# Full attention with each head of a group in 32 rows of its own

**Profile.** The page is one execution under the profiler, slowest core; times in us unless marked ns, Lnnn a source line. Parts: engine busy times, 40 slices in busy tenths (PEclk is TensorE's granted clock), DMA queues, the critical chain, the costliest instruction groups (busy, mean ns, idle before and its releaser), DMA issues.

```text
span 3325.6 us, 70350 instructions
## 1 busy us (share of the span) xinstructions
PE 2602.3 (78%) x22942; PEld 1691.8 (51%) x22942; DVE 1765.2 (53%) x5466; ACT 1480.1 (45%) x3114; POOL 1636.5 (49%) x1870
## 2 busy tenths in 40 slices
PE   2239967888888859942289959999999999959991
PEld 1227755666666646632278833333333333328881
DVE  4433326566555433246512248888888887732224
ACT  1213323444444423321145426667666676635450
POOL 5755554666553245557735561534436342234551
PEclk9999988999999879975599969999999999979996
DMA  7122222222221033222122221111111111012225
GB/s 161 46 60 78 80 75 81 68 72 73 71 64 55 26 99 98 78 87 89 63 73 74 73 77 37 42 50 39 54 38 44 51 33 37 20 31 69 74 75 163
DMA packets 264271, 222.58 MB, mean 67 GB/s; under 512 B 66278, under 2 KB 244460, under 8 KB 263404
## 3 DMA queue, kind: packets, MB, share of 16 engines
q1 hardware_dynamic: 229372, 146.98, 16.2%
q0 software_dynamic: 34560, 71.11, 6.6%
HBM read 114.00 MB, written 107.53 MB: 67 GB/s over the span
## 4 chain that ended last, share of the span: by engine, by line
PE 64%; DVE 10%; issue 8%; another core or an unknown queue 7%; ACT 4%; DMA 3%; SPq 3%; POOL 2%; ACTq 0%; POOLq 0%; DVEq 0%
PE PS L498 14%; PE PS L589 12%; PE PS L502 8%; PE PS L678 7%; PE PS L647 5%; PE PS L626 5%; PE PS L696 2%; PE PS L630 2%; DVE xr L1183 2%; PE PS L634 2%; ACT arena L826 2%; DVE mxs L1383 2%; PE PS L524 1%; PE PS L655 1%
## 5 line engine op out<-in xcount | busy, mean ns | idle before, releaser
L926 ACT ACTIVATE arena<-PS 128x512 f32<-128x512 f32 (+1 forms) x1344 | 698.7, 587 | 342.2 <-PE PS L647 150.6
L1069 POOL DMA_INDIRECT slot_inputs<-xs,slots x512 | 507.5, 991 | 656.5 <-DVE slots L1250 498.8
L1076 POOL DMA_INDIRECT choice_outputs<-arena x568 | 544.3, 958 | 517.1 <-DVE arena L1355 237.3
L1383 DVE TENSOR_REDUCE mxs<-PS 128x1 f32<-128x512 f32 x1024 | 652.1, 683 | 155.4 <-PE PS L626 134.3
L626 PE MATMUL PS<-w,q 96*128 96x512 f16 x1024 | 398.5, 391 | 24.1 <-DVE mxs L1383 19.4
L647 PE MATMUL PS<-q,w 100*128 100x512 f16 x1024 | 389.9, 383 | 18.1 <-ACT arena L926 18.0
L1386 DVE TENSOR_REDUCE mxs<-PS 128x2 f32<-128x320 f32 x512 | 245.0, 489 | 255.7 <-PE PS L634 193.2
L826 ACT ACTIVATE arena<-PS 128x256 f16<-128x256 f32 (+2 forms) x586 | 255.8, 446 | 267.2 <-PE PS L502 150.0
L884 ACT ACTIVATE arena<-PS,b1c 128x256 f32<-128x256 f32 x568 | 222.6, 475 | 256.3 <-PE PS L589 237.1
L1340 DVE TENSOR_TENSOR arena<-PS,arena 128x256 f16<-128x256 f32 x284 | 119.7, 421 | 407.7 <-issue 204.1
L589 PE MATMUL PS<-W,arena 128*128 x2272 | 290.5, 281 | 4.7 <-ACT arena L884 2.9
(11 more groups left out here) (180 smaller groups left out, 4082.4 us busy)
## 6 DMA issues: line engine op xcount, KB each, us to landing
arena<-slot_inputs SPq DMA_DIRECT2D x284, 129.0 KB
G<-choice_outputs SPq DMA_DIRECT2D x128, 256.0 KB
qk_parts<-qk SPq DMA_DIRECT2D x64, 256.0 KB, 2.1
q<-qk_parts SPq DMA_DIRECT2D x128, 96.0 KB
choice_outputs<-arena POOLq DMA_INDIRECT x568
slot_inputs<-xs,slots POOLq DMA_INDIRECT x512
qk_parts<-qk SPq DMA_DIRECT2D x64, 128.0 KB, 2.1
W<-qk_parts SPq DMA_DIRECT2D x128, 48.0 KB
```

Source lines behind the costliest of these rows:

```text
L926: activate(pT[:, u % PTR, 0:n], PS[:, SC0 + u % NSC[a], 0:n], ACT.Exp, scale=SCALE).then_inc(s_pe, 1)
L1069: g.indirect_dma_start(Xs, bass.IndirectOffsetOnAxis(ap=slots[:, s, c, k:k + 1], axis=0), xs[:, n % XSR, c, k], None).then_inc(s_scat[c][n ...
L1076: g.indirect_dma_start(Yt, bass.IndirectOffsetOnAxis(ap=xid[:, b % XRING, j, D:D + 1], axis=0), yb[:, b % YRING, j], None).then_inc(s_ysc[ ...
L1383: vec.tensor_reduce(mxs[:, m % 2, p % NT, QROWS + col:QROWS + col + 1], PS[:, MX0 + u % NMX], AX, ALU.max)\
```

**Timings so far.**

- median of 3 runs: 3328.71 us (3326.5 to 3328.82)
- profiled execution: 3327.68 us, span 3325.6 us
- TensorE / VectorE / ScalarE / GpSimd busy: 78% / 53% / 45% / 49%
- chain that ended last: PE 64%, DVE 10%, issue 8%, ACT 4%
- granted TensorE clock, mean: 0.906 of full speed
- median from issue to landing of a store of query or key parts: 2.1 us

**Computes.**

```python
x = x + 0.5 * _L0_ffn_ref(_layernorm(x), ...)      # 8 experts, top 2
x = x + _L0_attn_ref(_layernorm(x), ...)           # window of 32
x = x + 0.5 * _L0_ffn_ref(_layernorm(x), ...)
x = x + 0.5 * _L1_ffn_ref(_layernorm(x), ...)
x = x + _L1_attn_ref(_layernorm(x), ...)           # full attention
x = x + 0.5 * _L1_ffn_ref(_layernorm(x), ...)

def _L1_attn_ref(z, ln_w, ln_b, W_qkv, b_qkv, W_proj, b_proj):
    zn = (z - mu) / jnp.sqrt(var + 1e-05) * ln_w + ln_b
    qkv = (zn @ W_qkv + b_qkv).reshape(b, n, 3, H, DH)
    q, k, v = ...
    scores = jnp.einsum('bhqd,bhkd->bhqk', q, k) * scale
    attn = jax.nn.softmax(scores, axis=-1)
    msa = jnp.einsum('bhqk,bhkd->bhqd', attn, v)
    return z + (msa_cat @ W_proj + b_proj)
```

**Modification.** In the full attention, head j of a group now stands at rows 32j to 32j+23 of both `q3` and a key tile `k3` that holds all four heads of a group; no head needs a tile with zeros around it. Maxima are products over 24 rows, scores over 25, each with a tile position at its own rows; at each part the maxima are taken for the head `other(part)`, two away from the head of the scores. The 25th row of the keys is ones (all of `k3` is filled with ones once), that of the queries is the negated maximum. ScalarE writes the negated maxima, transposed into rows 0, 32, 64 and 96, to a new tile `nm`, and a transfer issued by SyncE moves these four rows to rows 24, 56, 88 and 120 of `q3`; the scores wait for that transfer. The maxima rows of the second group are made one step earlier. The keys have two buffers of whole sequences in place of six of half-sequence pieces. The windowed attention keeps its layout.

```diff
+MROWS = (HG - 1) * ST + 1
-        kzf = w0[:].bitcast(F16).rearrange("p (r j t) -> p r j t", r=KR, j=HG)
+        k3 = w0[:].bitcast(F16)[:, 0:2 * NG * T].rearrange("p (r g t) -> p r g t", r=2, g=NG)
+        mxa = mxs[:].rearrange("p a b c -> p (a b c)")[:, 0:2 * NG * (MROWS + NT)].rearrange("p (m g c) -> p m g c", m=2, g=NG)
+        nm = sb("nm", [P, 2, T], F16)
+        def other(part):
+            return (part + HG // 2) % HG
+
+        def moved(s, g):
+            return 16 * (s * NG // 2 + g // 2 + 1)
...
 # sync
+                pitch = ST if a else QR
-                        sp.dma_start(q3[QR * j:QR * (j + 1), n % 2], src[j]).then_inc(s_q3, 16)
+                        sp.dma_start(q3[pitch * j:pitch * j + QR, n % 2], src[j]).then_inc(s_q3, 16)
...
-                    if half == 1 and n >= 1:
+                    if half == 1 and n >= 1 and not a:
                         sp.wait_ge(s_sc, exps(a, n - 1, HALF * HG))
...
+                        dst = k3[pitch * j:pitch * j + QR, n % 2, gs] if a else kzw[QR * j:QR * (j + 1), at:at + HALF, j]
+                        sp.dma_start(dst, src[j][:, gs]).then_inc(s_k3[half], 16)
+
+                def max_rows(m, g):
+                    sp.wait_ge(s_mr, group(a, m, g))
+                    sp.dma_start(q3[QR:P:ST, m % 2, g], nm[0:MROWS:ST, g % 2]).then_inc(s_mw[g % 2], 16)
...
+                    if a and valid(t):
+                        for g in range(1, NG):
+                            max_rows(t, g)
                     if valid(t + 2):
                         parts(t + 2, 0, s_ql, s_qw, [s_q3])
                         parts(t + 2, 1, s_kl, s_kw, s_k3)
+                    if a and valid(t + 1):
+                        max_rows(t + 1, 0)
...
 # tensor
+                    row = ST * other(part)
...
-                        mm(PS[:, MX0 + u % NMX], q3[r, m % 2, g, qt * P:(qt + 1) * P], strip(a, m, g * HG + part)[r],
-                           start=True, stop=True).then_inc(s_ms, 1)
+                        r = slice(row, row + QR)
+                        mm(PS[:, MX0 + u % NMX], q3[r, m % 2, g, qt * P:(qt + 1) * P], k3[r, m % 2, g],
+                           start=True, stop=True, tile_position=(row, 0)).then_inc(s_ms, 1)
...
-                        pe.wait_ge(s_mr, group(a, s, p // HG))
+                        if full:
+                            pe.wait_ge(s_mw[p // HG % 2], moved(s, p // HG))
+                        else:
+                            pe.wait_ge(s_mr, group(a, s, p // HG))
...
-                        mm(o, strip(a, s, g * HG + part)[r, kt * P:(kt + 1) * P], q3[r, s % 2, g], start=True, stop=True)\
-                            .then_inc(s_sc, 1)
+                        r = slice(ST * part, ST * part + QR + 1)
+                        mm(o, k3[r, s % 2, g, kt * P:(kt + 1) * P], q3[r, s % 2, g], start=True, stop=True,
+                           tile_position=(ST * part, 0)).then_inc(s_sc, 1)
...
+                        if full:
+                            ins = turn(PS[0:MROWS, TB], mxa[:, m % 2, g, k:k + MROWS], P, ident[:], k * P)
...
-                    if p == 3 and valid(t):
+                    if p == (2 if full else 3) and valid(t):
                         max_rows(t, 1)
...
 # scalar
-                    if i >= 8 and i - 8 < KR and f % 2 == 0:
-                        kz = kzf if f else kzw
...
+                    if f == 2 and 0 <= i - 8 < 2:
+                        ins = copy(k3[:, i - 8], ones16[:, 0:NG].unsqueeze(2).broadcast_to([P, NG, T]))
...
+                    if full:
+                        if m * NG + g >= 2:
+                            eng.wait_ge(s_mw[g % 2], moved(m, g) - 16)
+                        copy(nm[0:MROWS, g % 2], PS[0:MROWS, TB], -1.0).then_inc(s_mr, 1)
...
 # vector
-                        col = p // NT * HG + part
-                        vec.tensor_reduce(mxs[:, m % 2, p % NT, QROWS + col:QROWS + col + 1], PS[:, MX0 + u % NMX], AX, ALU.max)\
+                        col = ST * other(part) + p % NT
+                        vec.tensor_reduce(mxa[:, m % 2, p // NT, col:col + 1], PS[:, MX0 + u % NMX], AX, ALU.max)\
                            .then_inc(s_mx, 1)
```

More of the change, by code:

```diff
@@ L262, in build @@
         s_mr = sem("neg_max_rows_ready")
+        s_mw = [sem("max_rows_moved0"), sem("max_rows_moved1")]
         s_sc = sem("scores_in_psum")
@@ L329, in second_at, with strip @@
             return (b - 4) // 6 if b % 6 == 4 and (b - 4) // 6 < len(second) else None
-        def strip(a, n, h):
-            return (kzf if a else kzw)[:, (n * NG + h // HG) % KR, h % HG]
+        def strip(n, h):
+            return kzw[:, (n * NG + h // HG) % KR, h % HG]
+        def other(part):
+            return (part + HG // 2) % HG
+        def moved(s, g):
+            return 16 * (s * NG // 2 + g // 2 + 1)
         CONSTS = 1
@@ L414, in attention @@
             def attention(a):
-                kz = kzf if a else kzw
+                pitch = ST if a else QR
                 def parts(n, part, s_lo, s_w, s_3):
@@ L444, in k_strips @@
                     at = (n * NG + half * HALF) % KR
+                    gs = slice(half * HALF, (half + 1) * HALF)
                     for j in range(HG):
-                        sp.dma_start(kz[QR * j:QR * (j + 1), at:at + HALF, j],
-                                     src[j][:, half * HALF:(half + 1) * HALF]).then_inc(s_k3[half], 16)
+                        dst = k3[pitch * j:pitch * j + QR, n % 2, gs] if a else kzw[QR * j:QR * (j + 1), at:at + HALF, j]
[3 more added lines that the diff above has]
+                    sp.dma_start(q3[QR:P:ST, m % 2, g], nm[0:MROWS:ST, g % 2]).then_inc(s_mw[g % 2], 16)
                 def window_values(n):
@@ L634, in maxima @@
                         ins = mm(o[:, i * KB + lo:(i + 1) * KB], q3[r, m % 2, p // HG, b * P:(b + 1) * P],
-                                 strip(a, m, p)[r, b * P - WIN + lo:(b + 1) * P], start=False, stop=i == 1)
+                                 strip(m, p)[r, b * P - WIN + lo:(b + 1) * P], start=False, stop=i == 1)
                     ins.then_inc(s_ms, 1)
@@ L654, in scores @@
                             c = slice(b * P, (b + 1) * P)
-                            ins = mm(o[:, c], strip(a, s, p)[r, c], q3[r, s % 2, g, c], start=False, stop=b == NT - 1)
+                            ins = mm(o[:, c], strip(s, p)[r, c], q3[r, s % 2, g, c], start=False, stop=b == NT - 1)
                     else:
@@ L661, in scores @@
                                 ins = mm(o[ST * j:ST * (j + 1), (b - 1) * WIN:b * WIN],
-                                         strip(a, s, g * HG + j)[r, b * P - WIN:b * P],
+                                         strip(s, g * HG + j)[r, b * P - WIN:b * P],
                                          q3[r, s % 2, g, b * P:b * P + WIN], start=False, stop=b == NT - 1,
@@ L713, in max_rows @@
                     for k in range(NT):
-                        ins = turn(PS[0:QROWS + HG, TB], mxs[:, m % 2, k, g * HG:g * HG + QROWS + HG], P, ident[:], k * P)
+                        if full:
+                            ins = turn(PS[0:MROWS, TB], mxa[:, m % 2, g, k:k + MROWS], P, ident[:], k * P)
+                        else:
+                            rows = mxs[:, m % 2, k, g * HG:g * HG + QROWS + HG]
+                            ins = turn(PS[0:QROWS + HG, TB], rows, P, ident[:], k * P)
                     ins.then_inc(s_mt, 1)
@@ L856, in routers @@
                         copy(big[i - 2][1][:, 0], stage[:, i - 2], WS).then_inc(s_hs, 1)
-                    if i >= 8 and i - 8 < KR and f % 2 == 0:
-                        kz = kzf if f else kzw
-                        if f == 0:
-                            eng.wait_ge(s_con, ALL_CONSTS)
-                        ins = copy(kz[:, i - 8], kpat[:].unsqueeze(2).broadcast_to([P, HG, kz.shape[3]]))
+                    if f == 0 and 0 <= i - 8 < KR:
+                        eng.wait_ge(s_con, ALL_CONSTS)
+                        ins = copy(kzw[:, i - 8], kpat[:].unsqueeze(2).broadcast_to([P, HG, T]))
                         if i - 8 == KR - 1:
+                            ins.then_inc(s_kz, 1)
+                    if f == 2 and 0 <= i - 8 < 2:
+                        ins = copy(k3[:, i - 8], ones16[:, 0:NG].unsqueeze(2).broadcast_to([P, NG, T]))
+                        if i - 8 == 1:
                             ins.then_inc(s_kz, 1)
@@ L935, in max_rows @@
                     eng.wait_ge(s_mt, group(a, m, g))
-                    copy(q3[QROWS:QROWS + HG, m % 2, g], PS[QROWS:QROWS + HG, TB], -1.0).then_inc(s_mr, 1)
+                    if full:
+                        if m * NG + g >= 2:
+                            eng.wait_ge(s_mw[g % 2], moved(m, g) - 16)
+                        copy(nm[0:MROWS, g % 2], PS[0:MROWS, TB], -1.0).then_inc(s_mr, 1)
+                    else:
+                        copy(q3[QROWS:QROWS + HG, m % 2, g], PS[QROWS:QROWS + HG, TB], -1.0).then_inc(s_mr, 1)
                 def values_in(n):
@@ L987, in attention @@
```

(2 more changed lines are left out.)

**After the run.** Slower: a run takes 1.4% more time than it did.

The changed kernel takes 3371.98 us (median of 9 runs, 3360.81 to 3394.99) against 3327.36 us of the kernel before (10 runs), a ratio of 1.0139, 95% interval 1.0115 to 1.0162. It is slower by about 45 us, and the time lies outside the predicted range. The profiled executions took 3379.21 us after and 3327.68 us before.

The account below looks back on a forecast made before the run. The prediction took VectorE to bound the full attention once TensorE's products overlap: 3329 us, minus 87 for sixteen shorter sequences, plus 5 for moving the maxima rows, gives 3247 us, range 3195 to 3330.

Parts of the forecast that it names:

- strongest way to a slower kernel: Full attention: half left at 1.2 GHz, TensorE needing 85 us a sequence there, about 3480 us; all slower outcomes had 0.13.
- The rival's own time: About 3480 us for the kernel, if half of the full attention ran at 1.2 GHz; slower outcomes together 0.13.
- If row groups overlap likewise, each pair costs 0.22 us: Full attention: neighbouring products overlap, 0.22 us a pair instead of 0.44; TensorE's need falls from 56.5 to about 42.5 us a sequence.
- VectorE then bounds, 94% busy, 5.4 us less a sequence: Full attention: VectorE's 50.8 us of work at some 94% busy gives 54 us a sequence, 87 us less over sixteen.
- The moved rows cost 5 us: Transfer of maxima rows in full attention: mostly hidden, 0.3 us a sequence allowed for queueing, 5 us in all.

**Why the prediction was wrong.**

The prediction was 3247 us; the kernel takes 3372, 1.4% more than before (3327). Its sum was: neighbouring products overlap, VectorE then sets the pace at 94% busy, that is 5.4 us less for each of sixteen sequences, and moving the maxima rows costs 5 us. Two steps of it failed. It took TensorE's full clock for granted, a loss that it named as a rival and put at nothing in the sum; and VectorE did not come to set the pace at 94% busy, so that the gain of the overlap was mis-sized.

- **Main cause: the granted clock.** Products of 24 and 25 rows left TensorE at 1.2 GHz for part of the full attention, and what that cost exceeded what the overlap won. The kernel before has a clock of 1.00 between 2100 and 2700 us with TensorE 95% busy; with its products cut to 24 rows (and the softmax left out) it had 0.75 at 99% busy, and the kernel took 3558 us against 3338. The changed kernel has 0.88 there and 0.68 from its 2788th us to the end of the stage (before: 0.91 in the like stretch). The prediction named this as its strongest way to a slower kernel, with thinner and more interrupted products as the condition, and gave all slower outcomes 0.13; it had no row with products as thin. Interruptions are not needed: the clock was 0.77 at 99% busy in the changed kernel with all products in one group of rows. The rival's own time was also not what its numbers give: eight sequences at 85 us and eight at 54 make about 3496 us, not 3480.
- **What the clock costs.** With the maxima rows made as late as before (see below), two of the first four steps of a sequence took 7.2 us together where the clock happened to be full and 9.5 us where it was low, with the same instructions; the kernel before needs 8.8 us for them. Put together from single steps at full clock (4.24 us from the changed kernel, then 2.91, 4.30 and 3.96, and 41.3 for the other twelve), a sequence would take about 56.7 us in place of 59.4. This is an estimate; over sixteen sequences it would be 43 us less than before, about 3284 us. The kernel took 3353, so the low clock cost some 70 us by this estimate.
- **"If row groups overlap likewise, each pair costs 0.22 us": right.** Four products start within 10 ns. With the overlap taken away from the changed kernel, by computing all in one group of rows, the time rose from 3372 to 3650 us, and the shortest steps at full clock from 3.06 to 3.41 us.
- **"VectorE then bounds, 94% busy, 5.4 us less a sequence": mis-sized.** In the twelve later steps of a sequence, where the clock is nearly always full, the gain was 1.6 us, 0.13 us a step in place of the 0.34 forecast. VectorE's work there was 36.8 us before and after, and its busy share rose from 85% to 88%, not to 94%. The shortest steps went from 3.31 to 3.06 us and lasted that long also where VectorE was busy for only 1.90 us. What holds them is a loop. With three banks, the fourth maxima product of a step waits for VectorE's first reduction of that step. From this fourth product it takes TensorE 1.89 us to reach the next step's first one, as values (0.98 us) and transposes (0.59 us) are queued between, and another 1.17 us until that one is reduced (0.38 for the product, 0.68 for the reduction, the rest between them) and the next fourth may start: 3.06 us. Two sets of zero products put into that loop (0.44 us) lengthened such steps by 0.43 us.
- **"The moved rows cost 5 us": right for the transfer, wrong in what was left out.** No row shows the scores waiting for the transfer in the changed kernel. But making the rows of the second group in step 2 instead of step 3 put their transposes behind the router's bank of PSUM: 1.4 us of waiting a sequence. With that step restored alone the kernel took 3353 us, 19 less; the early step made alone in the kernel before cost 0.33%, 11 us. The diff showed the earlier step; the prediction never asked who held the bank then.
- **The balance.** From the first maxima product to the last value product the stage is 51 us longer in the two profiled executions. The eleven steady sequences (from about 2120 us) give 23 us of it, each with 1.6 us won and some 3.7 us lost at its head; the last three, where TensorE has less to do and the clock is 0.68, give 26. Of the 3.7 us, 1.9 go with the earlier rows: with them in step 3 the head takes 18.0 us, not 19.9.
- **What stays open.** No run shows the overlapped products at full clock throughout without added work, so that the 56.7 us remain an estimate: filling the gaps raised the clock to 0.93 and 0.97, but cost more than it gave. With two products of 128 rows added to every step, two sequences did run at full clock and took 60.5 us, where the others took 62 to 66 us at 0.92 to 0.97; 7 us of TensorE's work in each was the added one. No run shows either what exactly about a thin product brings the clock down.

The Trainium skill ("TensorE: Matmul & The Clock Gate", Part 1, What's actually happening) says that the gate follows how busy TensorE has been. Taken as the busy time of the profile, that does not fit the measurements here: 99% busy with 24 rows had 0.75 and 0.77, 95% busy with 96 and 100 rows had 1.00. The measurements decide.

**What to carry to other kernels.**

Before small products are spread over groups of rows, look for rows of the kernel that show the granted clock with products as thin; if there are none, run the thin products alone first, since a halved clock slows everything else on TensorE too (the value products of a step took 1.80 in place of 1.05 us). An engine's busy share does not say how much faster a neighbour may let it go: follow the loop through the banks, here the fourth product of a step and all that is queued behind it. When work moves to an earlier step, list who holds the bank that it takes.

**What the runs showed of the hardware.**

- With products of 512 columns, TensorE had a granted clock of 0.75 at 99% busy with 24 rows, and of 1.00 at 95% busy with 96 and 100 rows. At full clock the thin product is no faster: 374 to 385 ns in the median with 24 or 25 rows, 379 ns with 96 and 100.
- Products in four different groups of 32 rows started within 10 ns of each other, and each still took 0.38 us.
- More products over 128 rows brought the clock of the changed kernel up although they did nothing of use: 32 of 512 columns a sequence from 0.88 to 0.95, and 40 sets of four side by side of 16 columns to 0.93.
- The clock did not repeat from sequence to sequence, with the same work: in the changed kernel with all products in one group of rows, five neighbouring sequences took 68.1 us each at 0.85, the next one 104.6 us at 0.52, and, after one of 76 us, four took 82 to 83 us at 0.69.
